# One routing pass for all 16 images, serial loads of the second layout, and other gate banks

### Which function is being tuned?

```python
# first layer (B=16, E=16 experts)
p = mean(x, (2, 3))
h = relu(bn(p @ rw1.T)); g = sigmoid(bn(h @ rw2.T))
rweights = softmax(g @ rw3.T + rb3)
w = einsum('be,eoihw->boihw', rweights, experts)      # own 3x3 weights per image
out = conv3x3_per_image(x, w)
cw = sigmoid(bn(relu(bn(mean(out, (2, 3)) @ ca_w1.T)) @ ca_w2.T))
out = out * cw[:, :, None, None]
sp = concat([mean(out, channel), max(out, channel)])
sw = sigmoid(bn(conv7x7(sp, sa_w)))
x = out * sw + x
# second layer
out = pact(bn(conv3x3(x, wquant(w1))), a1)            # clip and round to 255 levels
out = pact(bn(conv3x3(out, wquant(w2))), a2)
y = requant(out, a3 / 255) + requant(x, a3 / 255)
return pact(y, a3)
```

### Which lines change?

Routing (`route_hidden` to `route_mix`) runs once for all 16 images ahead of the first convolution, with a mix of 128 columns in three banks (`trio_ps`) in place of two of 64 in two. All four groups of x are loaded ahead of the experts, and ScalarE and VectorE each sum one half of every group. The band waits for the weights, and each of the eight `xb` loads waits for the one before it. The gates of unit 1 are spread into four banks at once. In TensorE's program the channel gate of unit 0 stands ahead of unit 1's first convolution, two pixel turns stand earlier, and the warm-up counts differ.

```diff
-        turn_ps = pb("turn_ps", [P, 2 * HALF])
-        gate_ps = pb("gate_ps", [P, HALF])
+        trio_ps = pb("trio_ps", [P, 3 * HALF])
+        turn_ps = trio_ps[:, 0:2 * HALF]
+        gate_ps = trio_ps[:, 2 * HALF:3 * HALF]
...
-            return conv_ps[r][:, :] if u == 0 else turn_ps[:, HALF * (r % 2):HALF * (r % 2 + 1)]
+            return bank(1, u, r)
...
-            load_group(0)
-            load_group(1)
+            for g in range(G):
+                load_group(g)
             sp.dma_start(ex[:, :, :].rearrange("p k f -> p (k f)"), experts).then_inc(ex_in, 16)
-            load_group(2)
-            load_group(3)
...
+            sp.wait_ge(w_in, 16 * 4)
             sp.dma_start(band[:, :, :, :].rearrange("p a u c -> p (a u c)"), band_rows).then_inc(band_in, 16)
+            sp.wait_ge(band_in, 16)
             for u in range(UNITS):
                 for h in range(2):
                     for s in range(2):
                         sp.dma_start(xb[quad(2 * h + s), u, :, :], x_b[u, h, s]).then_inc(xb_in[u], 16)
+                        sp.wait_ge(xb_in[u], 16 * (2 * h + s + 1))
...
             for u in range(UNITS):
+                mixed_centre(u)
+                mixed_right(u)
             for r in (0, 2):
                 empty_first(0, r)
-            mixed_right(1)
...
+            weight_scales()
+            for u in range(UNITS):
+                mixed_left(u)
+                mixed_right(u)
             empty_first(0, 1)
             empty_first(0, 3)
-            mixed_right(1)
+            chan_gate(0)
             weight_integers(0)
-            chan_gate(0)
             weight_integers(1)
...
+            def route_mix():
+                pe.wait_ge(rmat_ok, UNITS)
+                pe.wait_ge(ex_in, 16)
                 for a in range(3):
                     for k in range(OB):
-                        mm = nc.tensor.matmul(turn_ps[0:3 * C, 256 * a + 64 * k:256 * a + 64 * (k + 1)], ex[:, k, 3 * C * a:3 * C * (a + 1)],
-                                              route_mat[:, u, :, :, :].rearrange("p r o s -> p (r o s)"), start=True, stop=True)
+                        mm = nc.tensor.matmul(trio_ps[0:3 * C, HALF * a + P * k:HALF * a + P * (k + 1)], ex[:, k, 3 * C * a:3 * C * (a + 1)],
+                                              route_mat[:, :, :, :, :].rearrange("p u r o s -> p (u r o s)"), start=True, stop=True)
...
             for n in range(TAPS):
                 tap_products(0, 0, n)
-                if n == 1:
-                    route_hidden(1)
-                if n == 3:
-                    route_gate(1)
-                if n == 4:
-                    route_logits(1)
-                if n == 6:
-                    route_spread(1)
-                if n == 7:
-                    route_mix(1)
             turn_scales()
-            keep_warm(4, misc_ps[:, :])
+            keep_warm(3, misc_ps[:, :])
+            chan_hidden(0)
+            keep_warm(1, early)
+            chan_gate(0)
             for n in range(TAPS):
-                if n == 0:
-                    chan_hidden(0)
                 tap_products(0, 1, n)
-                if n == 1:
-                    chan_gate(0)
-                if n == 4:
+                if n == 2:
                     turn_pixels(0, 0)
                     turn_pixels(0, 1)
                 if n == 6:
                     turn_pixels(0, 2)
-                if n == 8:
                     turn_pixels(0, 3)
             pe.wait_ge(w2_int_ok, 1)
-            keep_warm(5, gate_ps[:, :])
             spatial_conv(0)
             chan_hidden(1)
-            keep_warm(2, early)
+            keep_warm(1, early)
             chan_gate(1)
-            keep_warm(4, early)
+            keep_warm(1, early)
...
-                if n == 8:
-                    turn_gates(1)
-            spread_gates(1, (0, 1))
-            keep_warm(6, gate_ps[:, :])
-            spread_gates(1, (2, 3))
-            keep_warm(10, gate_ps[:, :])
+            turn_gates(1)
+            keep_warm(2, turn_ps[:, 0:HALF])
+            spread_gates(1)
+            pe.wait_ge(*emptied(1, 0, 0))
+            keep_warm(12, early)
```

More of the change, by code:

```diff
@@ L54 @@
 UNITS = 2
+IMAGES = UNITS * 2 * Q
 YROWS = ROWS + 2
@@ L104, in build @@
         x_sum = sb("x_sum", [P, G])
-        waste = sb("waste", [P, G, 2, HALF], mybir.dt.bfloat16)
+        waste = sb("waste", [P, G, HALF], mybir.dt.bfloat16)
         x_diag = sb("x_diag", [P, G, Q])
[L107 to L115, removed]
+        r_hid = sb("r_hid", [Q, IMAGES])
+        r_exp = sb("r_exp", [C, IMAGES])
+        r_gate = sb("r_gate", [C + 1, IMAGES])
+        r_max = sb("r_max", [IMAGES, 1])
+        r_num = sb("r_num", [IMAGES, E])
+        r_den = sb("r_den", [IMAGES, 1])
+        r_inv = sb("r_inv", [IMAGES, 1])
+        r_wgt = sb("r_wgt", [IMAGES, E * OE])
+        r_spread = sb("r_spread", [P, IMAGES])
         c_sum = sb("c_sum", [P, UNITS, Q])
@@ L205, in gate_bank @@
         def gate_bank(u, r):
-            return conv_ps[r][:, :] if u == 0 else turn_ps[:, HALF * (r % 2):HALF * (r % 2 + 1)]
+            return bank(1, u, r)
         def mixed_copy(u, r, b, a0, a1):
-            src = turn_ps[quad(b), 256 * a0:256 * a1].rearrange("p (a k r f) -> p r a k f", a=a1 - a0, k=OB, r=Q)[:, r]
+            src = trio_ps[quad(b), HALF * a0:HALF * a1].rearrange("p (a k v r f) -> p v r a k f", a=a1 - a0, k=OB, v=UNITS, r=Q)[:, u, r]
             dst = mixed[quad(r), u, a0:a1, b, :].rearrange("p a (k f) -> p a k f", k=OB)
@@ L328, in _, with sum_x @@
         def _(act):
-            def sum_x(g, half):
+            def sum_x(g):
                 act.wait_ge(x_in[g], 16)
[L331 to L349, removed]
+                nc.scalar.activation(waste[:, g, :], xa[:, g, 0:HALF], ACT.Copy, accum_out=x_half[:, g, 0:1]).then_inc(sum_act, 1)
@@ new lines, in route_hidden, with route_gate @@
+            def route_hidden():
+                act.wait_ge(rhid_mm, 1)
+                act.wait_ge(prep_ok, 6)
+                nc.scalar.activation(r_hid[:, :], misc_ps[0:Q, HID0:HID0 + IMAGES], ACT.Relu, scale=nsmall[0:Q, RG1:RG1 + 1],
+                                     bias=small_sb[0:Q, RB1:RB1 + 1]).then_inc(rhid_ok, 1)
+            def route_gate():
+                act.wait_ge(rgate_mm, 1)
+                nc.scalar.activation(r_exp[:, :], misc_ps[0:C, GATE0:GATE0 + IMAGES], ACT.Exp, scale=nsmall[0:C, RG2:RG2 + 1],
+                                     bias=nsmall[0:C, RB2:RB2 + 1]).then_inc(rexp_ok, 1)
@@ L351, in mixed_centre, with route_softmax @@
+            def route_softmax():
+                act.wait_ge(rmax_ok, 1)
+                nc.scalar.activation(r_num[:, :], misc_ps[0:IMAGES, LOGIT0:LOGIT0 + E], ACT.Exp, bias=r_max[:, :],
+                                     accum_out=r_den[:, :]).then_inc(rnum_ok, 1)
             def mixed_centre(u):
-                act.wait_ge(mix_mm, u + 1)
+                act.wait_ge(mix_mm, 1)
                 for r in range(Q):
@@ L412, in _ @@
             act.dma_start(params_sb[:, NEARLY:NPARAMS], params[:, NEARLY:NPARAMS]).then_inc(ident_in, 16)
-            sum_x(0, 0)
-            sum_x(1, 0)
+            for g in range(G):
+                sum_x(g)
             act.wait_ge(par_in, 16)
[L416 to L423, removed]
-            route_hidden(1)
-            route_gate(1)
-            route_softmax(1)
-            mixed_centre(1)
+            route_hidden()
+            route_gate()
+            route_softmax()
+            for u in range(UNITS):
+                mixed_centre(u)
+                mixed_right(u)
             for r in (0, 2):
                 empty_first(0, r)
-            mixed_right(1)
             chan_hidden(0)
@@ L443, in _ @@
             gate_turned(1)
-            halo(1)
             act.wait_ge(bn_ok, 1)
@@ L447, in _ @@
                 quantise(1, 0, i)
+            halo(1)
             for i in (0, 2):
@@ L471, in _ @@
             nc.vector.memset(idle[:, :], 0.0).then_inc(idle_ok, 1)
-            nc.vector.memset(r_gate[C:C + 1, :, :], 1.0).then_inc(zero_wgt, 1)
+            nc.vector.memset(r_gate[C:C + 1, :], 1.0).then_inc(zero_wgt, 1)
             nc.vector.memset(ones[:, :], 1.0).then_inc(zero_wgt, 1)
@@ L477, in sum_x, with route_diag @@
                 nc.vector.tensor_reduce(x_half[:, g, 1:2], xa[:, g, HALF:PIX], AX.X, ALU.add).then_inc(sum_dve, 1)
[L479 to L487, removed]
+            def route_diag():
+                dve.wait_ge(sum_act, G)
+                dve.wait_ge(sum_dve, G)
+                step(nc.vector.tensor_tensor(x_sum[:, :], x_half[:, :, 0], x_half[:, :, 1], ALU.add))
+                shape = [P, G, Q]
+                nc.vector.tensor_tensor(x_diag[:, :, :], mask.unsqueeze(1).to_broadcast(shape),
+                                        x_sum[:, :].unsqueeze(2).to_broadcast(shape), ALU.mult).then_inc(xdiag_ok, 1)
             def small_constants():
@@ L496, in small_constants @@
```

(119 more changed lines are left out.)

### What did one profiled run look like?

The page is one execution under the profiler, slowest core; times in us unless marked ns, Lnnn a source line. Parts: engine busy times, 40 slices in busy tenths (PEclk is TensorE's granted clock), DMA queues, the critical chain, the costliest instruction groups (busy, mean ns, idle before and its releaser), DMA issues.

```text
span 120.3 us, 4451 instructions
## 1 busy us (share of the span) xinstructions
PE 92.8 (77%) x2021; PEld 48.9 (41%) x2021; DVE 56.1 (47%) x146; ACT 36.3 (30%) x85; POOL 26.4 (22%) x52
## 2 busy tenths in 40 slices
PE   6999999419997999988998999797999864451000
PEld 2343843101373454455434556232678753240000
DVE  1373380101359638483398522059720909806910
ACT  4225571101029280223904001101700404406640
POOL 4072000000020061000088000062700000600990
PEclk9999999995999999999999999999999999999655
DMA  2994999932000000000000000000000000420583
GB/s 63 396 422 161 244 187 173 197 89 61 1 8 0 8 0 5 0 0 5 0 0 5 0 5 0 0 5 0 5 0 5 5 5 0 109 76 0 166 264 94
DMA packets 4129, 8.33 MB, mean 69 GB/s; under 512 B 784, under 2 KB 1552, under 8 KB 4112
## 3 DMA queue, kind: packets, MB, share of 16 engines
q1 hardware_dynamic: 3312, 6.82, 21.5%
q0 software_dynamic: 512, 1.05, 3.0%
q10 hardware_dynamic: 288, 0.20, 0.6%
HBM read 5.96 MB, written 2.10 MB: 67 GB/s over the span
## 4 chain that ended last, share of the span: by engine, by line
PE 73%; issue 12%; POOL 5%; ACT 4%; DVE 4%; POOLq 0%
PE conv_ps L749 18%; PE conv_ps L874 11%; PE conv_ps L761 8%; PE gate_ps L874 6%; PE turn_ps L761 5%; POOL out L325 5%; PE turn_ps L730 4%; PE conv_ps L773 4%; PE turn_ps L833 4%; PE turn_ps L773 3%; PE misc_ps L846 3%; PE turn_ps L868 2%; PE gate_ps L761 2%; ACT levels L404 1%; DVE mixed L527 1%
## 5 line engine op out<-in xcount | busy, mean ns | idle before, releaser
L749 PE MATMUL conv_ps<-xa,mixed 32*32 32x496 f32 (+3 forms) x576 | 22.8, 615 | 4.6 <-issue 4.4
L874 PE MATMUL conv_ps<-idle 128*128 128x512 f16 x52 | 15.3, 440 | 1.2 <-DVE idle L471 1.2
L325 POOL DMA_DIRECT2D out<-conv x16 | 8.3, 527 | 22.7 <-ACT conv L409 22.7
L587 DVE TENSOR_REDUCE stats<-turn_ps 128x16 f32<-128x512 f32 x16 | 10.0, 684 | 5.7 <-PE turn_ps L833 5.7
L749 PEld LDWEIGHTS conv_ps<-xa,mixed 32*32 32x32 f32 x576 | 7.5, 106 | 12.0 <-issue 10.2
L316 POOL TENSOR_TENSOR y<-conv,xb 128x512 f32<-128x512 f32 x4 | 5.5, 1390 | 27.3 <-DVE conv L601 27.3
L761 PE MATMUL conv_ps<-y,w_int 32*32 32x496 f32 (+3 forms) x288 | 10.0, 580 | 0.5 <-issue 0.5
L761 PE MATMUL turn_ps<-y,w_int 32*32 32x496 f32 (+3 forms) x144 | 9.5, 579 | 0.8 <-issue 0.8
L761 PE MATMUL misc_ps<-y,w_int 32*32 32x496 f32 (+3 forms) x72 | 9.5, 580 | 0.0
L761 PE MATMUL gate_ps<-y,w_int 32*32 32x496 f32 (+3 forms) x72 | 9.5, 580 | 0.0
L773 PE MATMUL turn_ps<-qa,w_mat 32*32 32x496 f16 (+3 forms) x144 | 5.0, 373 | 5.1 <-issue 5.1
(11 more groups left out here) (132 smaller groups left out, 148.8 us busy)
## 6 DMA issues: line engine op xcount, KB each, us to landing
xa<-in_x SPq DMA_DIRECT2D x4, 512.0 KB, 6.3
xb<-in_x SPq DMA_DIRECT2D x8, 256.0 KB, 10.8
out<-conv SPq DMA_DIRECT2D x16, 64.0 KB, 2.0
out<-conv POOLq DMA_DIRECT2D x16, 64.0 KB, 2.1
ex<-in_experts SPq DMA_DIRECT2D x1, 576.0 KB, 6.4
band<-in_band_rows SPq DMA_DIRECT2D x1, 384.0 KB, 15.6
w_raw<-in_w_rows SPq DMA_DIRECT2D x2, 144.0 KB
w_cols<-in_w_turned SPq DMA_DIRECT2D x2, 144.0 KB
```

What stands on the lines that cost most here:

```text
L325: pool.dma_start(out_b[u, r, 1, s], conv[quad(2 + s), u, r, :]).then_inc(low_done, 16)
L587: ins = nc.vector.tensor_reduce(dst, pixels, AX.X, op)
L749: return nc.tensor.matmul(dst, mixed[quad(row), u, a, b, s::2], src[:, rows + top:rows + low, left + b - 1:right + b - 1], start=start, st ...
L874: nc.tensor.matmul(ps, idle[:, 0:P], idle[:, :], start=True, stop=True)
```

### What were the times without the change?

| what | value |
|---|---|
| time, median of 3 runs | 123.42 us (121.65 to 123.56) |
| profiled execution | 122.36 us, its span 120.3 us |
| TensorE busy | 92.8 us (77%) |
| VectorE, ScalarE, GpSimd busy | 56.1, 36.3, 26.4 us |
| share of TensorE in the chain that ended last | 73%, and "issue" 12% |
| the 22 warm-up products ahead of the first routing product | 1.18 to 8.65 us |
| mean granted TensorE clock | 0.952 |

### What was predicted before the run?

TensorE was taken to bound the kernel nearly from end to end. Gains of 10.8 us less costs of 3.7 us left 7 us gained, giving 116.4 us, with a range of 113.0 to 120.2 us.

### Did it help?

The edit saved 10.1% of the run time.

The changed kernel takes 110.37 us (median of 4 runs, 109.34 to 110.71); the kernel before took 123.49 us on the same chip (4 runs, 121.65 to 123.65). The ratio is 0.8993, 95% interval 0.8842 to 0.9145. The profiled executions took 110.21 us (span 108.4) and 122.36 us (span 120.3), so the traces account for 11.9 of the 13.1 us.

What follows compares the result with a forecast made beforehand.

Steps and rivals of the forecast that it cites:

- the hole and the slow clock around it: Unit 0's first convolution: loading one at a time takes back 3.5 us of the 4.44 us hole, 1.5 us of slow clock.
- Taking the routing and the mix out from between the taps: First convolution: mixing unit 1 separately goes, 2.20 us, plus about 0.6 us of small routing products.
- the stretch of the statistics: Unit 1's first convolution: turning the last pixels two taps earlier hides the 1.30 us statistics wait.
- the dearer front: Ahead of the first convolution: waiting for groups 2 and 3 costs 2.3 us, the wider mix about 0.8 us more.
- the channel gate: Ahead of unit 1's convolution: placing the channel gate there adds about 0.6 us.
- The wait for groups 2 and 3: Front: last sum near 9.6 us, first routing product near 10.9 instead of 8.65 us, a cost of 2.3 us.
- the wider mix: Front: one mix twice as wide costs about 0.8 us more than one narrow mix.
- The strongest case against the change: Hole stays with its slow clock (5 us not won), clock falls during routing (2 us more): about 123.4 us, no faster.
- The gates of unit 1 in four banks: Spread of unit 1's gates: four banks drop the second spread of 1.09 us.
- fewer warm-ups and less copying together: Two fewer warm-ups and less copying before the evacuation give about 0.6 us.

### Why the direction was right and the size too small

The forecast was 116.4 us with 113.0 to 120.2; the kernel takes 110.37 us, below the range. By its terms 7.1 us were to be gained, and the traces show 11.9. Two of its steps carry most of that gap: the hole and the slow clock around it were put at 5.0 us and were worth 6.9, and the last two convolutions and what follows were put at nothing and gave 2.06. Taking the routing and the mix out from between the taps adds 1.0 us and the stretch of the statistics 0.8; the dearer front takes back 0.7 us, and the channel gate 0.2.

**The main cause, named rightly and sized too small.** The prediction took the 4.44 us hole in unit 0's first convolution for TensorE's instructions held up by queued loads, and put 5.0 us on it (3.5 for the hole, 1.5 for the slow clock behind it). The kernel before with nothing but the serial loads took 113.67 us against 122.37, 8.7 us less, of which 6.9 us lay in this one stretch (first convolution to channel gate, 21.59 to 14.70 us). The first 16 KB instruction packet began at 24.0 us with the loads queued and at 16.6 us with them in series, 6.3 us nearer to the start of the convolution. The changed kernel with its loads queued again had a hole of 2.02 us once more and took 113.82 us against 110.6 us. Loads that queue ahead of TensorE's instructions, and so hold it up in the first convolution, are the largest single cause of the measured outcome.

The step that failed here is the size of this term. With serial loads the hole was gone as a whole, 4.44 us and not 3.5, and the remaining 2.46 us of the 6.9 are what ran slowly around it, not 1.5. I had taken the slow clock's price from the average of a 6 us window. In single pieces more shows: at the full clock, in the changed kernel, the 288 products of this convolution took 9.45 us, 33 ns each. Behind the hole 17 recorded products took 1.89 us and 64 took 3.06 us, where that rate gives 0.56 and 2.1 us (the granted clock was 0.50 from 27 to 30 us), so by this estimate 2.3 us were lost there.

The Trainium skill, "Runtime: NRT & Kernel Launch", section "Instruction fetch mechanics", says that instructions are refilled in blocks of 16 KiB over a DMA queue that the sequencer drives while the current block runs, and that the cost of a block boundary is "mostly hidden". The trace agrees with the blocks (15 packets, 0.25 MB) and not with the cost here: one boundary stood for 4.44 us behind queued loads, and in the last two convolutions of the kernel before two stood for 1.57 and 1.64 us, with the DMA engines at a busy share of 0.04 or less.

**The gains of the two halves overlap, which the prediction treated as a sum.** Serial loads alone gave 8.7 us, the rest of the change alone 8.55 us (122.37 to 113.82), both together 12.3 us (122.92 to 110.6), not 17. The forecast's terms give the rest alone 2.1 us, as they count neither a hole that shrinks by it nor the last convolutions. With the rest alone, TensorE reached the late block at 25.39 instead of 22.29 us, the hole was 2.02 us, and the clock stayed full. TensorE stood still for less, as it came there later. The overlap works against the gain, so it is no reason why the forecast was too small.

**The fourth hole at the end was missed.** This step failed too: the prediction had no term for the last two convolutions. They and what follows took 24.94 us instead of 27.00. Before, four issue holes lay there (1.57, 1.64, 1.73, 1.74 us), after, three (1.47, 1.34, 1.74 us). The change shortened TensorE's program by 45 products (1,976 recorded instead of 2,021), and the first hole there moved back by 45 products, from behind 170 to behind 215. With 46 more products in the changed kernel it stood behind 169, a fourth hole was back, and the stretch took 26.4 us. In a second profile of the changed kernel the stretch took 25.2 us with three holes. One run speaks against a fixed price of a hole: the kernel before with 41 more products had three holes there, the clock fell to 0.56 behind the third, and the stretch took 26.5 us all the same.

**The statistics.** Turning the last pixels earlier (three of unit 0's four turns stand two taps earlier) was put at 1.30 us, the wait it hides; the stretch from unit 1's first convolution to the spatial convolution shrank by 2.09 us. Beyond the 1.30 us, 0.31 us is unit 0's channel-gate product, which left this stretch for the one ahead of it (where the change pays 0.77 us), 0.17 us is the four turns (1.02, 0.59 and 0.60 us before, twice 1.02 us after), and the last 0.3 us is that the nine taps run in fewer pieces. The wait was sized rightly, what went with it wasn't counted.

**The cost at the front was 3.78 us, put at 3.1, and of another make.** The wait for groups 2 and 3 was put at 2.3 us; the first routing product came 1.35 us later (10.00 against 8.65), as the sums stood 1.3 to 1.5 us apart and began earlier, and the wider mix cost 0.63 us (2.88 against 2.25), not 0.8. Most of the rest is the clock: TensorE had no work for 2.13 us, and from 12 to 15 us, among the later routing products, its clock was at 0.50 (1.2 GHz). In a second profile of the changed kernel, after 1.74 us, it stayed at 1.00 (2.4 GHz), and the first convolution began at 19.02 instead of 20.50 us. The strongest case against the change had two halves, a hole that stays and a clock that falls in this wait, and the second was put at 2 us. It happened, and cost 1.5 us in one profile of three: with only 46 products added near the end of the program, TensorE waited 1.25 us, the clock stayed full, and the first convolution began at 18.97 us.

**What held.** The gates of unit 1 in four banks gave 0.94 us (forecast 1.09). Four fewer warm-up products ahead of the spread of unit 0's gates gave 0.71 us, where 0.6 us was put on fewer warm-ups and less copying together; in a second profile of the changed kernel the clock was 0.50 in that place (47 to 50 us), and nothing was gained (5.39 us against 5.36). The channel gate ahead of unit 1's convolution cost 0.77 us (forecast 0.6). Taking the routing and the mix out from between the taps was put at 2.8 us: against the run with serial loads alone, the stretch shrank by another 3.8 us (14.70 to 10.93). The mix is 2.20 us of it; the rest is the small routing products and the left copies of unit 1's weights, which stood in the chain for 1.52 us (27.38 to 28.90 us in that run) ahead of the evacuation, and of which the forecast counted only a part.

**What stays open.** How the DMA engines choose between the loads and an instruction packet wasn't settled. With 0.5 MB of the queue held back the packet came 1.5 us sooner, 1.0 us of it against the start of the convolution, and the hole was still 3.42 us (121.47 us in all, with one execution at 118.36). With the boundary 39 products earlier in the program the packet came at 21.0 us, in the middle of full traffic, and the hole was 2.64 us. About 1.2 us of the measured 13.1 us lies outside the two traces, for the most part as the profiled execution of before took 122.36 us and the median is 123.49; side by side on another chip the two kernels lay 12.3 us apart.

### What carries over to other kernels?

Look at an "issue" hole on an engine together with the instruction queue in the DMA view: if an instruction packet begins late and the hole ends 2 to 3.3 us behind it, bulk loads that nobody needs yet should go out one at a time (here a kernel 8.7 us faster for ten waits in the loading queue, with no compute engine touched; holding back only the last two of eight took 1.0 us off the hole). Price a hole with what runs slowly around it, by the time of one product at full clock, and not by a window's average. Where a program is dense at its end, count whether a change that shortens it drops a hole there. And don't add up the gains of two changes that both act on the same wait.

### What was not expected of the hardware?

- With little other traffic the products of the last two convolutions outran their instructions: each 16 KB packet was followed by the end of a hole some 2.2 to 2.7 us after it began (98.4 to 101.12 us, 102.6 to 104.85 us before), and 46 more products in the program brought back a whole hole (26.4 us against 24.9 from the third convolutions on).
- How long TensorE stood still doesn't alone tell whether its clock falls. The clock fell towards the end of holes of 4.44, 3.42 and 2.64 us, or just behind them, and stayed full through one of 2.02 us, yet it also fell behind one of 1.97 us in the last two convolutions of another run, and stayed full there behind one of 2.29 us; ahead of the first routing product it fell after 2.13 us in one run and stayed full after 1.74 us in another.
